# A third input buffer for the layernorm of the kernel's own rows, each load issued one row block earlier

**Profiler page.** The page is one execution under the profiler, slowest core; times in us unless marked ns, Lnnn a source line. Parts: engine busy times, 40 slices in busy tenths (PEclk is TensorE's granted clock), DMA queues, the critical chain, the costliest instruction groups (busy, mean ns, idle before and its releaser), DMA issues.

```text
span 5302.9 us, 79043 instructions; the slowest of 8 cores (5263.1 to 5302.9 us)
## 1 busy us (share of the span) xinstructions
PE 4651.2 (88%) x27024; PEld 2202.6 (42%) x27024; DVE 2304.7 (43%) x4604; ACT 1693.6 (32%) x3075; POOL 100.4 (2%) x194
## 2 busy tenths in 40 slices
PE   1879855688877999999999999999999999969999
PEld 1434322344433444444444444444444444434444
DVE  3110014444424555565555555556555555511111
ACT  4100000445423444444444444444444444410000
POOL 0000000000000000000000000000000000000000
PEclk8889988799988999999999999999999999989999
DMA  4324661433326203303302000000000000044443
GB/s 129 64 54 91 129 94 46 150 116 129 123 84 114 39 17 54 55 1 55 54 15 40 15 15 1 15 15 1 15 15 10 5 13 5 1 162 130 126 135 104
DMA packets 154566, 322.81 MB, mean 61 GB/s; under 512 B 37056, under 2 KB 111040, under 8 KB 135808
## 3 DMA queue, kind: packets, MB, share of 16 engines
q0 software_dynamic: 24560, 137.38, 14.2%
q1 hardware_dynamic: 129632, 180.38, 10.2%
HBM read 368.31 MB, written 90.70 MB: 87 GB/s over the span
## 4 chain that ended last, share of the span: by engine, by line
PE 76%; DMA 8%; DVE 6%; issue 4%; ACT 3%; DVEq 2%; ACTq 0%; SPq 0%; POOLq 0%
PE ps L1098 18%; PE ps L1021 18%; PE ps L1362 8%; PE ps L468 6%; PE ps L769 6%; PE ps L1027 5%; PE ps L1074 4%; DMA qnope_scr<-qn_stg 2%; PE ps L773 2%; PE ps L1370 2%; DVEq L61 2%; PE ps L1030 2%; DVE stats L1039 1%; DMA xbuf<-xown 1%; ACT probsb L1060 1%
## 5 line engine op out<-in xcount | busy, mean ns | idle before, releaser
L1021 PE MATMUL ps<-ckvfm,qlat 128*128 128x512 bf16 x4608 | 1113.9, 383 | 54.0 <-ACT probsb L1060 31.4
L1098 PE MATMUL ps<-ckvtm,probsT 128*128 128x512 bf16 x4608 | 1102.1, 380 | 15.7 <-DVE stats L1039 8.1
L1060 ACT ACTIVATE probsb<-ps,stats 128x1024 bf16<-128x1024 f32 (+1 forms) x640 | 652.3, 1019 | 522.3 <-DVE stats L1039 522.3
L1098 PEld LDWEIGHTS ps<-ckvtm,probsT 128*128 128x128 bf16 x4608 | 418.3, 98 | 599.6 <-issue 175.3
L1021 PEld LDWEIGHTS ps<-ckvfm,qlat 128*128 128x128 bf16 x4608 | 421.8, 98 | 496.9 <-issue 108.3
L1362 PE MATMUL ps<-attn_cat,woutb 128*128 128x512 bf16 x2048 | 450.9, 381 | 37.5 <-DMA b2b<-b_c 28.9
L1044 DVE TENSOR_REDUCE stats<-ps 128x1 f32<-128x1024 f32 (+1 forms) x384 | 419.1, 1091 | 37.1 <-issue 2.7
L1074 PEld LDWEIGHTS ps<-idb,probsb 128*128 128x128 bf16 x4608 | 309.7, 98 | 154.0 <-issue 6.8
L86 ACT COPY probsT<-ps 128x1024 bf16<-128x1024 bf16 x320 | 296.3, 926 | 227.3 <-PE ps L1074 227.1
L1074 PE MATMUL ps<-idb,probsb 128*128 128x128 bf16 x4608 | 361.9, 219 | 0.0
L1027 PE MATMUL ps<-krdup,qropefm 64*128 64x512 bf16 x1152 | 358.9, 383 | 0.0
(11 more groups left out here) (146 smaller groups left out, 3882.8 us busy)
## 6 DMA issues: line engine op xcount, KB each, us to landing
xbuf<-xkv SPq DMA_DIRECT2D x64, 1024.0 KB, 9.6
wout_c<-wout POOLq DMA_DIRECT2D x16, 2048.0 KB, 19.5
woutb<-wout_c POOLq DMA_DIRECT2D x16, 2048.0 KB, 8.9
xbuf<-xown SPq DMA_DIRECT2D x16, 1024.0 KB, 7.1
xdb<-xown SPq DMA_DIRECT2D x64, 256.0 KB, 7.4
out_own<-outb SPq DMA_DIRECT2D x64, 256.0 KB, 4.2
wbuf<-wqd POOLq DMA_DIRECT2D x12, 1024.0 KB, 8.6
wbuf<-wqn POOLq DMA_DIRECT2D x32, 384.0 KB, 5.8
```

Of the source, the lines that this page charges most:

```text
L1021: st=(rc == 0): e.matmul(o, l, r, start=st, stop=False))
L1060: e.activation(o, i, ACT.Exp, bias=b, accum_out=l))
L1098: e.matmul(o, l, r, start=st, stop=sp))
```

**Old kernel.**

| what | value |
|---|---|
| time, median of 2 | 5312.87 us (5312.77 to 5312.97) |
| profiled execution, own time | 5304.43 us |
| its span, slowest core (core 4) | 5302.9 us |
| spans of the eight cores | 5263.1 to 5302.9 us |
| TensorE busy over the span | 4651.2 us (88%) |
| VectorE busy | 2304.7 us (43%) |
| ScalarE busy | 1693.6 us (32%) |
| DMA `xbuf<-xown` on the chain that ended last | 1% |

**Task.**

```python
xn = _layernorm(x, axis=-1)            # (x - m) / sqrt(v + 1e-5)
c_q = xn @ w_q_down                    # 4096 -> 1536
q_nope = c_q @ w_q_up_nope             # 32 heads x 128
q_rope = rope(c_q @ w_q_up_rope)       # 32 heads x 64
c_kv = xn @ w_kv_down                  # 4096 -> 512
k_rope = rope(xn @ w_k_rope)           # 64
scores = (q_nope.wuk @ c_kv.T + q_rope @ k_rope.T) / sqrt(192)   # causal
out = (softmax(scores) @ c_kv).wuv @ w_out
experts: scores = xn @ Wr.T; top 16, softmax; h = xn.A * gate; h.B * 2
x = x + out + experts
```

**Patch.** A third buffer `xbuf2` of 128 x 4096 float32 is placed in a part of another pool that this stage does not use, with a semaphore of its own. For the eight blocks of the core's own rows, block c uses buffer c mod 3, and its load is put into the SyncE queue ahead of the work on block c-1, so that it waits for the normalization of block c-3. The small statistics and the bfloat16 copies keep two slots. The key/value stage calls the helpers without the new argument and keeps its two buffers.

```diff
         xbuf = [pview(poolf, "xbuf0", (128, 4096), F32, 0),
-                pview(poolf, "xbuf1", (128, 4096), F32, 16384)]
+                pview(poolf, "xbuf1", (128, 4096), F32, 16384),
+                pview(pool2, "xbuf2", (128, 4096), F32, 16384)]
...
-        def emit_ln_stats_a(xsrc_row_ap, slot, preloaded=None):
-            sx = f"yx{slot}"
+        def ln_load(xsrc_row_ap, bslot):
+            sx = f"yx{bslot}"
+            kb.wait("sync", "V", lnfree[("V", bslot)])
+            kb.wait("sync", "S", lnfree[("S", bslot)])
+            dma("sync", sx, xbuf[bslot][:, 0:2048], xsrc_row_ap[:, 0:2048])
+            return dma("sync", sx, xbuf[bslot][:, 2048:4096],
+                       xsrc_row_ap[:, 2048:4096])
+
+        def emit_ln_stats_a(xsrc_row_ap, slot, preloaded=None, bslot=None):
+            if bslot is None:
+                bslot = slot
+            sx = f"yx{bslot}"
             if preloaded is None:
-                kb.wait("sync", "V", lnfree[("V", slot)])
-                kb.wait("sync", "S", lnfree[("S", slot)])
-                dma("sync", sx, xbuf[slot][:, 0:2048], xsrc_row_ap[:, 0:2048])
-                nl = dma("sync", sx, xbuf[slot][:, 2048:4096],
-                         xsrc_row_ap[:, 2048:4096])
+                nl = ln_load(xsrc_row_ap, bslot)
             else:
                 nl = preloaded
-            xb = xbuf[slot][:]
+            xb = xbuf[bslot][:]
...
-            lnfree[("V", slot)] = v_xn
+            lnfree[("V", bslot)] = v_xn
...
+        nlq = {0: ln_load(XOWN[0:128, :], 0)}
         for ch in range(8):
-            emit_ln_stats_a(XOWN[ch * 128:(ch + 1) * 128, :], ch % 2)
+            if ch + 1 < 8:
+                nlq[ch + 1] = ln_load(XOWN[(ch + 1) * 128:(ch + 2) * 128, :],
+                                      (ch + 1) % 3)
+            emit_ln_stats_a(XOWN[ch * 128:(ch + 1) * 128, :], ch % 2,
+                            preloaded=nlq[ch], bslot=ch % 3)
             if ch > 0:
                 vp = emit_ln_stats_b((ch - 1) % 2)
```

More of the change, by code:

```diff
@@ L320, in build_nc @@
         kb.drain("vector")
-        lnfree = {("V", 0): 0, ("V", 1): 0, ("S", 0): 0, ("S", 1): 0}
+        lnfree = {("V", 0): 0, ("V", 1): 0, ("S", 0): 0, ("S", 1): 0,
+                  ("V", 2): 0, ("S", 2): 0}
         def R(nm, slot):
             return ST[nm + ("Z" if slot else "")]
-        def emit_ln_stats_a(xsrc_row_ap, slot, preloaded=None):
-            sx = f"yx{slot}"
-            if preloaded is None:
-                kb.wait("sync", "V", lnfree[("V", slot)])
-                kb.wait("sync", "S", lnfree[("S", slot)])
-                dma("sync", sx, xbuf[slot][:, 0:2048], xsrc_row_ap[:, 0:2048])
-                nl = dma("sync", sx, xbuf[slot][:, 2048:4096],
-                         xsrc_row_ap[:, 2048:4096])
+        def ln_load(xsrc_row_ap, bslot):
[9 more added lines that the diff above has]
+            sx = f"yx{bslot}"
+            if preloaded is None:
+                nl = ln_load(xsrc_row_ap, bslot)
             else:
                 nl = preloaded
-            xb = xbuf[slot][:]
+            xb = xbuf[bslot][:]
             kb.wait("vector", sx, nl)
@@ L352, in emit_ln_stats_a @@
                 accum_out=R("xsum2", slot)))
-            lnfree[("S", slot)] = s_sq
-            lnpend[slot] = (xb, s_sq)
+            lnfree[("S", bslot)] = s_sq
+            lnpend[slot] = (xb, s_sq, bslot)
         def emit_ln_stats_b(slot):
-            xb, s_sq = lnpend[slot]
+            xb, s_sq, bslot = lnpend[slot]
             kb.wait("vector", "S", s_sq)
@@ L425, in stage_barrier @@
                 for nm, v in snap.items():
-                    if nm in ("yx0", "yx1"):
+                    if nm in ("yx0", "yx1", "yx2"):
                         continue
```

**Estimate beforehand.** The prediction took the layernorm's two-buffer load loop to set the pace ahead of all projections. Six blocks falling from 106.5 to 85.9 us save 20.6 us, less about 1 us for gaps, giving 5294 us, range 5283 to 5308 us.

**Effect.** New time over old: 0.9968, so close to no change.

The changed kernel takes 0.9968 of the time of the kernel before, with a 95% interval of 0.9957 to 0.9979: from 5312.87 us that is 17.0 us less (11 to 23 us), about 5296 us.

The account below looks back on a forecast made before the run.

Parts of the forecast that it names:

- The load was the wait in the loop of two buffers: Layernorm of own rows: each next load, 7.3 to 7.4 us, delays ScalarE's squares; blocks come every 17.75 us.
- ScalarE's chain sets the new pace, 14.32 us a block: Layernorm with loads hidden: squares, root, normalization, transposes and last evacuation remain, 14.32 us a block.
- Six blocks save 20.6 us, less 1 us: Layernorm, squares of block 1 to block 7: 106.5 us becomes 85.9 us, with about 1 us off for small gaps.
- The first loads are not hurt by a third one queued with them: Layernorm start: served in order, block 1 is not delayed; if shared, 5 to 10 us later, gain 10 to 15 us.
- Two weight loads stand beside the load of block 1: Layernorm start: block 1's load takes 27.52 us on the chain with two weight loads beside it.
- The gain reaches the end nearly whole: Work behind block 7 keeps its order and lengths, TensorE waiting for all of it, so nearly the whole gain arrives.
- A lower granted clock could turn it over (about 5340 us): Long matmul stretches behind: one hundredth less than 0.950 costs about 50 us of busy TensorE, giving about 5340 us.

**Why the prediction was right.**

The main cause, shown: the kernel is faster because the load of each 2 MB block of the core's own rows no longer stands between the normalization of one block and ScalarE's squares of the next. A block takes 14.5 us where it took 18.3 us, and the first projection, for which all eight blocks must be ready, starts at 146.8 us instead of 169.3 us, as means over the cores. With the third buffer kept and only the early issue taken back, it starts at 167.1 us, and loads of 7.1 to 9.1 us are on the chain again (core 4). The whole kernel gains 17.0 us (11 to 23 us).

- **The load was the wait in the loop of two buffers.** The forecast read this from loads of 7.3 to 7.4 us on the chain. Right in kind; over all cores and blocks such a load took 7.0 to 10.8 us. With 2 MB more to load for each of six blocks the kernel with two buffers started its first projection 34.5 us later (mean of cores 0 to 3), and the one with three buffers 0.2 us earlier (mean of all).
- **ScalarE's chain sets the new pace, 14.32 us a block.** This was read from a block of the old trace in which the load did not matter (from the squares at 34.50 us to the evacuation that ends at 48.82 us). Measured: 14.53 us, on core 1 and as the mean of the cores, or 1.3 us more for six blocks where the forecast had about 1 us for all gaps. Some of it is the gap of 0.08 us before the next squares and one of 0.39 us at block 3. And later turns are longer inside than the first: the first turn, like the block that the forecast read, has 2.55 us from the start of the normalization to that of the transposes (41.76 to 44.31 us), the second 2.66 us (56.16 to 58.82 us) and the others as much. That this chain sets the pace is shown: with ScalarE's third pass over each block (2.1 us, the plain sum of its second half) left out, the first projection started 14.8 us earlier still.
- **Six blocks save 20.6 us, less 1 us.** Right for the core from which it was read: on core 4 the six blocks went from 106.5 to 87.2 us, 19.3 us less. Low for the stage, which gained 22.5 us as the mean of eight cores. Core 4 had the earliest start of the first projection before (164.5 us, mean 169.3 us), and the others had waited longer: the loads of blocks 2 to 7 took 7.5 us on average on core 4 and 9.3 us on core 2, and a block 17.75 us and 19.5 us. Hiding the loads takes this difference away too: a block takes 14.5 to 14.6 us on every core, and the starts spread over 12 us before and over 2 us after.
- **The first loads are not hurt by a third one queued with them.** The forecast left this open, at 5 to 10 us. The squares of block 1 began at 35.9 us as the mean of the cores, against 35.7 us before. On core 1 the two halves of block 2, queued by 8.6 us, landed 2.9 and 5.8 us behind block 1, so the queue served block 1 first. The Trainium skill says so of descriptors in one queue ("DMA: Bandwidth & Descriptors", Two DMAs through the same engine are not ordered): they start in order, though their completion is not ordered. By that rule block 2 takes next to nothing from block 1, and the trace agrees, with 0.2 us.
- **Two weight loads stand beside the load of block 1.** Its 27.4 us on the chain are not all its own: block 0's 2 MB are queued ahead of it, and GpSimd's two weight loads move in the same time. The DMA queues of core 4 of the kernel before, first 40 us (packets, MB, share of the 16 engines' time):

```profile
q1 hardware_dynamic: 1152, 4.46, 38.0%
q0 software_dynamic: 288, 2.10, 34.0%
```

  The weight loads (q0) took 13.6 us of the engines' time for 2.10 MB and the loads of SyncE (q1) 15.2 us for 4.46 MB, together 28.8 us, about all of the time up to the landing of block 1 at 34.4 us. The Trainium skill ("DMA: Bandwidth & Descriptors", Issuing engines are not separate DMA queues) says that DMAs of all queues share 16 engines and interleave; the trace agrees with these two shares. No run here changed those weight loads, so what block 1 would gain without them is not shown.
- **The gain reaches the end nearly whole.** 22.5 us at the first projection, 21.6 us at the router, 17.3 us of mean span, 17.0 us by the ratio. About 0.5 us of the loss is clock: on four cores of the changed kernel the first projection matmuls begin at a granted clock of 0.50, the level of 1.2 GHz (634 ns where the others take 379 ns), and from the first of the 128 matmuls to the start of the last it is 28.3 us as the mean of the cores, against 27.8 us before. That too is scatter between executions: two cores began so in the kernel before, and six with the early issue taken back. The rest falls between the router and the key/value stage (21.6 us ahead at the one, 15.2 us at the other), where one execution of each cannot tell a loss from scatter: the key/value stage starts at 933.4 us in the kernel without ScalarE's third pass, 17.3 us ahead of the changed one's 950.7 us, with 14.8 us ahead at the first projection.
- **A lower granted clock could turn it over (about 5340 us).** It did not: 0.948 to 0.954 over the cores, as before (0.948 to 0.955).

The forecast of 5294 us stands against 5296 us. The mechanism was right; that the number is so close is partly luck. Two small misses cancelled: the stage gave 3 us more than forecast, and by the end some 5 us of it were gone, which is not explained; the interval of the whole gain, 11 to 23 us, is wider than that.

**What to carry to other kernels.**

Where a load waits for a buffer that is freed late in the loop, read the chain: if it goes from the last use of a buffer through the load to its next first use, every microsecond of the load counts, and one more buffer with the load issued one turn earlier takes the load off the chain. What it buys is not the length of the load but the difference to the next chain: here loads of 7.0 to 10.8 us were hidden and a block gained 3.8 us (mean), because the transposes and evacuations had already run beside the load. That next chain can be read in the old trace, from the part of a turn that does not wait for a load; turns times the difference gave 20.6 us here, and 19.3 us were measured on the core from which it was read. Take such a wait from all cores and not from one (the mean was 22.8 us), and size it against the span: 22.5 us off a start at 169.3 us came out as 0.3% of this kernel.

**What was not expected.**

- A second 2 MB queued with the first cost less than the first. With two buffers the load of a block took 8.4 us on the chain (mean of cores 0 to 3), and 13.2 us with 2 MB of extra loads queued ahead of it, 4.8 us more; the blocks came 5.8 us later each, since the issue of the two extra DMAs takes about 1 us as well. With three buffers and the extra loads core 2 moved 292 GB/s on average for 80 us. The Trainium skill gives 6.15 us for one transfer of 1 MB with the neighbouring core idle ("DMA: Bandwidth & Descriptors", Bandwidth), as the time in which the DMA engines are busy, for a DMA issued by GpSimd. That is not the same measure as here, where all eight cores loaded, two DMAs of 1 MB were queued at a time, and 1 MB landed 7.1 us after its issue before the change (core 4) and 7.4 us after it (core 1), as medians.
- Hidden extra loads were not free for the kernel. With three buffers and the added loads, the stages ran level with the changed kernel up to the last key/value matmul (1538.0 us against 1538.8 us), and then the first score matmul came at 1623.9 us against 1609.6 us. On all eight cores the slowest of the loads that open that stage took longer to land, 53.0 to 61.5 us against 30.7 to 47.8 us. On core 0 the loads that open that stage took up to 60.0 us to land, against 35.1 us, as the view of their tile says; first the changed kernel, then the one with the added loads:

```profile
DMA to landing us min/median/max: 10.5/25.2/35.1
```

```profile
DMA to landing us min/median/max: 4.5/28.7/60.0
```

The kernel with two buffers and the added loads shows it too (52.1 to 60.9 us). In the kernels without added loads only single cores came near it (57.4 us on core 7 of the kernel before). Nothing is loaded more in that stage, and why loads issued 1400 us later land later is open. It is the reason why the verdict on the added loads is taken from the stage and not from the whole time.
